# A graph network layer with two normalisations: edges laid over lanes first, spread blank records, and another order of the last stage's end

**Profiler page.** The page is one execution under the profiler, slowest core; times in us unless marked ns, Lnnn a source line. Parts: engine busy times, 40 slices in busy tenths (PEclk is TensorE's granted clock), DMA queues, the critical chain, the costliest instruction groups (busy, mean ns, idle before and its releaser), DMA issues.

```text
span 4671.9 us, 75183 instructions
## 1 busy us (share of the span) xinstructions
PE 3520.4 (75%) x15915; PEld 2554.7 (55%) x15916; DVE 2405.6 (51%) x7105; ACT 1604.7 (34%) x4212; POOL 3409.2 (73%) x3664
## 2 busy tenths in 40 slices
PE   8999999999999999989998544444443555655563
PEld 6555555555555555548887444444443555555452
DVE  6556555565655556542327322222222766666666
ACT  5554545555455554536667211111110000000000
POOL 2777777777777777776764777777777777777775
PEclk9999999999999999999999555555555877777775
DMA  8544444444444444439993111111112534444445
GB/s 248 147 141 139 137 139 139 140 138 142 138 137 140 138 141 139 141 118 301 294 293 98 58 53 53 53 53 53 53 53 80 130 103 107 107 107 106 103 104 90
DMA packets 432969, 590.25 MB, mean 126 GB/s; under 512 B 65472, under 2 KB 349632, under 8 KB 431328
## 3 DMA queue, kind: packets, MB, share of 16 engines
q0 software_dynamic: 128512, 318.04, 22.6%
q1 hardware_dynamic: 304400, 271.57, 20.7%
HBM read 412.14 MB, written 197.28 MB: 130 GB/s over the span
## 4 chain that ended last, share of the span: by engine, by line
POOL 62%; issue 21%; PE 9%; DVE 2%; POOLq 2%; DMA 2%; SPq 1%; ACT 0%; DVEq 0%; ACTq 0%
POOL s_rows L549 16%; POOL arena L602 16%; POOL d_rows L589 15%; POOL arena L541 15%; PE ps L1082 7%; POOLq L318 1%; PE ps L903 1%; DMA arena<-s_rows 1%; DMA arena<-x_half,idx 1%; SPq L412 1%; POOLq L319 1%; DVE stats L1492 0%; DVE arena L1489 0%; DVE arena L1483 0%; PE ps L1138 0%
## 5 line engine op out<-in xcount | busy, mean ns | idle before, releaser
L589 POOL DMA_INDIRECT d_rows<-arena,adr x832 | 804.7, 967 | 298.8 <-issue 251.3
L602 POOL DMA_INDIRECT arena<-x_half,idx x832 | 801.5, 963 | 253.6 <-issue 246.8
L541 POOL DMA_INDIRECT arena<-y_rows,idx x784 | 756.8, 965 | 296.2 <-issue 238.6
L549 POOL DMA_INDIRECT s_rows<-arena,adr x784 | 770.8, 983 | 254.9 <-issue 254.0
L1138 PE MATMUL ps<-agg,arena 128*128 x1664 | 415.2, 428 | 489.6 <-ACT arena L800 483.1
L1008 PE MATMUL ps<-f3s,arena 128*128 128x256 f32 x3136 | 730.1, 386 | 41.2 <-ACT ps L680 36.8
L1190 PE MATMUL ps<-arena 128*128 128x128 f32 x1664 | 334.3, 363 | 505.6 <-DMA arena<-x_half,idx 477.0
L997 PE MATMUL ps<-arena,f2s 128*128 128x512 f32 x1568 | 705.1, 592 | 0.4 <-ACT arena L652 0.4
L1008 PEld LDWEIGHTS ps<-f3s,arena 128*128 128x128 f32 x3136 | 582.2, 190 | 185.1 <-ACT ps L680 98.9
L1402 DVE TENSOR_TENSOR arena<-arena,ps 128x512 f32<-128x512 f32 x392 | 270.0, 689 | 790.3 <-PE ps L1008 786.1
L1138 PEld LDWEIGHTS ps<-agg,arena 128*128 128x128 f32 x1664 | 356.9, 317 | 541.9 <-issue 541.8
(11 more groups left out here) (219 smaller groups left out, 5245.0 us busy)
## 6 DMA issues: line engine op xcount, KB each, us to landing
arena<-s_rows SPq DMA_DIRECT2D x104, 1048.0 KB, 5.7
arena<-d_rows SPq DMA_DIRECT2D x52, 1040.0 KB
arena<-de_rows SPq DMA_DIRECT2D x392, 128.0 KB, 3.8
d_rows<-arena,adr POOLq DMA_INDIRECT x832, 2.3
arena<-x_half,idx POOLq DMA_INDIRECT x832
s_rows<-blank_s SPq DMA_DIRECT2D x98, 131.0 KB, 3.2
arena<-y_rows,idx POOLq DMA_INDIRECT x784, 3.3
s_rows<-arena,adr POOLq DMA_INDIRECT x784
```

Of the source, the lines that this page charges most:

```text
L541: pool.indirect_dma_start(gath[b][:, t, :], None, y_rows, bass.IndirectOffsetOnAxis(ap=idx[b][:, t:t + 1], axis=0)).then_inc(gathered[b], 16)
L549: pool.indirect_dma_start(s_rows, bass.IndirectOffsetOnAxis(ap=adr[b][:, t:t + 1], axis=0), msg[b][:, t, :], None).then_inc(scattered[b], 16)
L589: pool.indirect_dma_start(d_rows, bass.IndirectOffsetOnAxis(ap=adr2[b][:, t:t + 1], axis=0), drow[b][:, t, :], None).then_inc(scattered_d[ ...
L602: pool.indirect_dma_start(gath2[b][:, t, :], None, x1_half, bass.IndirectOffsetOnAxis(ap=idx2[b][:, t:t + 1], axis=0)).then_inc(gathered2[ ...
```

**Timings so far.**

| | before |
|---|---|
| median of 3 runs | 4671.46 us (4670.85 to 4673.03) |
| the profiled execution | 4673.62 us, span 4671.9 us |
| PE busy | 3520.4 us (75%) |
| POOL busy | 3409.2 us (73%) |
| DVE busy | 2405.6 us (51%) |
| ACT busy | 1604.7 us (34%) |
| DMA | 590.25 MB, mean 126 GB/s |
| chain that ended last | POOL 62%, issue 21%, PE 9% |

**Computes.**

```python
d = edge_weight                                    # row, col = src, dst
r = exp(-0.5 * ((d[:, None] - centers) / (abs(widths) + EPS_W)) ** 2) * envelope(d)[:, None]
r = silu(r @ rbf_w1 + rbf_b1) @ rbf_w2 + rbf_b2
W = silu(silu(r @ filt_w1 + filt_b1) @ filt_w2 + filt_b2) @ filt_w3 + filt_b3
agg = segment_sum((x[col] @ node_w + node_b) * W, row)
o = layernorm(x + agg) * ln_g + ln_b
x = layernorm(x + o * sigmoid(o @ gate_w + gate_b))

fwd = segment_sum(d[:, None] * x[col, :128], row) / clip(deg_row, 1)[:, None]
bwd = segment_sum(d[:, None] * x[row, 128:], col) / clip(deg_col, 1)[:, None]
x = layernorm(x + concatenate([fwd, bwd], -1))
```

**Patch.**

1. Edges are laid over lanes first: edge e stands in lane e // 784, tile e % 784. Before it was lane e % 128, tile e // 128.
2. Blank records of `s_rows` name node 6250 + a number of their lane from 0 to 15 (before: all name node 6271), and the 352 pad edges name 22 nodes in turn as `dst`.
3. The last stage's end: ScalarE puts the means of the second half into PSUM banks 4 to 7 (`back_means`), and VectorE adds four blocks at once to `agg` (`merge`). One statistic over 256 features replaces two over 128, but for the last block. Indices and one-hots of the last eight groups have a place of their own. The output goes in four parts (0 to 20, 20 to 40, 40 to 48, 48) in place of eight stores behind three parts.

```diff
+PARTS = ((0, 20, 0), (20, 40, 12), (40, NB - 1, 4), (NB - 1, NB, 1))
+G2 = G1 - RING
...
+        hot_l = [take(GT, P) for _ in range(RING)]
+        idx_l = take(RING * GT).bitcast(i32)
...
-            for c in range(CHUNKS):
-                sp.wait_ge(last_vector, c + 1)
-                sp.wait_ge(last_scalar, c + 1)
-                lo, hi = c * CB, min((c + 1) * CB, NB - 1)
+            for k, (lo, hi, by_vector) in enumerate(PARTS):
+                if by_vector:
+                    sp.wait_ge(last_vector, k)
+                if hi - lo > by_vector:
+                    sp.wait_ge(last_scalar, k + 1)
                 sp.dma_start(out_n[:, lo:hi, :], agg_n[:, lo:hi, :]).then_inc(out_done, 16)
...
             def gather2(g, q, b):
-                hold(pool, idx2_staged, g + 1)
+                last = fixed(g) and g >= G2
+                if last:
+                    hold(pool, last_idx, 1)
+                else:
+                    hold(pool, idx2_staged, g + 1)
...
-            def normalise(c):
-                for j in range(c * CB + VB, min((c + 1) * CB, NB - 1)):
+            def normalise(k):
+                lo, hi, by_vector = PARTS[k]
+                act.wait_ge(last_rstd, k + 1)
+                for j in range(lo + by_vector, hi):
...
+            def back_means(lo, hi):
+
+                for k in range(lo, hi):
+                    if k >= QB:
+                        act.wait_ge(merged, k - QB + 1)
+                    for n in range(k * QB, min(k * QB + QB, NB)):
+                        last = A(ps[:, 4 + k % QB, n % QB * HALF:(n % QB + 1) * HALF],
+                                 acc[:, n * ACW:n * ACW + HALF], ACT.Copy, scale=rdeg[1][:, n:n + 1])
+                    last.then_inc(means_set, 1)
...
-            act.wait_ge(last_rstd, 1)
-            for c in range(CHUNKS - 1):
-                normalise(c)
+            act.wait_ge(degrees_set, 1)
+            back_means(0, 9)
+            normalise(0)
+            back_means(9, QUADS)
+            normalise(1)
             for n in range(NB - SLOTS, NB - 1):
                 forth_out(n)
-            act.wait_ge(last_rstd, 2)
-            normalise(CHUNKS - 1)
+            normalise(2)
             forth_out(NB - 1)
...
-            for f, v in enumerate((-1.0, float(PAD_NODE), 0.0, -1.0)):
+            for f, v in ((0, -1.0), (2, 0.0), (3, -1.0)):
...
+            step(V.tensor_scalar(tpl_s[:, H + 2:H + 3], mask_o[:, 0:1], float(N), None, ALU.add))
...
-            def merge(c):
-
-                for n in range(c * CB, (c + 1) * CB):
-                    rows_of = agg[:, n * H + HALF:(n + 1) * H]
-                    V.scalar_tensor_tensor(rows_of, acc[:, n * ACW:n * ACW + HALF], rdeg[1][:, n:n + 1],
-                                           rows_of, ALU.mult, ALU.add).then_inc(merged, 1)
-                for n in range(c * CB, (c + 1) * CB):
-                    dve.wait_ge(merged, n + 1)
-                    V.bn_stats(half_stats[:, n, 1, :], agg[:, n * H + HALF:(n + 1) * H])
+            def merge(lo, hi):
+
+                for k in range(lo, hi):
+                    n0, n1 = k * QB, min(k * QB + QB, NB)
+                    rows_of = agg_n[:, n0:n1, HALF:H]
+                    dve.wait_ge(means_set, k + 1)
+                    V.tensor_tensor(rows_of, rows_of,
+                                    ps[:, 4 + k % QB, 0:(n1 - n0) * HALF].rearrange("p (n f) -> p n f", f=HALF),
+                                    ALU.add).then_inc(merged, 1)
...
+            def statistics(k):
+                lo, hi, _ = PARTS[k]
+                dve.wait_ge(merged, -(-hi // QB))
                 for n in range(lo, hi):
                     dve.wait_ge(forth_set, n + 1)
-                    last = V.bn_stats(half_stats[:, n, 0, :], agg[:, n * H:n * H + HALF])
+                    last = V.bn_stats(half_stats[:, n, 0, :], agg[:, n * H:(n + 1) * H])
                 step(last)
...
+            sums_back(G1 - 1, 7)
+            dve.wait_ge(addedd, GT * G1)
+            degrees()
+            V.tensor_copy(idx_l, rec[:, G2 * GT:G1 * GT, 1]).then_inc(last_idx, 1)
+            for g in range(G1 - LEAD, G2):
+                hots_forth(g, 0, g % RING)
+            merge(0, 5)
+            for g in range(G2, G2 + 2):
+                hots_forth(g, 0, g % RING)
+            statistics(0)
+            last_roots(0)
+            for g in range(G2 + 2, G1):
+                hots_forth(g, 0, g % RING)
+            merge(5, QUADS)
+            statistics(1)
+            last_roots(1)
+            normalise(1)
+            statistics(2)
+            last_roots(2)
+            normalise(2)
+            last_block()
+            last_roots(3)
+            normalise(3)
...
+    pad_nodes = N + np.arange(P * EC - E) % (NP - N)
...
-        "src": arr(edges(src, PAD_NODE).reshape(EC, P).T), "dst": arr(edges(dst, PAD_NODE).reshape(EC, P).T),
-        "wgt": arr(edges(edge_weight, 0.0).reshape(EC, P).T), "wrow": edges(edge_weight, 0.0)[None],
+        "src": arr(edges(src, PAD_NODE).reshape(P, EC)), "dst": arr(edges(dst, pad_nodes).reshape(P, EC)),
+        "wgt": arr(edges(edge_weight, 0.0).reshape(P, EC)), "wrow": arr(edges(edge_weight, 0.0).reshape(P, EC).T.reshape(1, P * EC)),
```

More of the change, by code:

```diff
@@ L39 @@
 EPS_LN = 1e-5
-VB = 4
+QB = 4
+QUADS = -(-NB // QB)
+PARTS = ((0, 20, 0), (20, 40, 12), (40, NB - 1, 4), (NB - 1, NB, 1))
 SLOTS = 4
@@ L202, in build @@
         hot_f = [take(GT, P) for _ in range(RING)]
+        stats_at = at
         hot_d = [take(GT, P) for _ in range(2)]
         at = half_at
+        hot_l = [take(GT, P) for _ in range(RING)]
+        idx_l = take(RING * GT).bitcast(i32)
+        assert at <= half_at + 2 * CT * DW
+        at = stats_at
         half_stats = take(NB, 2, 6)
@@ L207, in build @@
         last_eps, last_halved, last_newton, last_inv, last_shift = take(NB), take(NB), take(NB), take(NB), take(NB)
-        PARTS = ((0, NB - CB), (NB - CB, NB - 1), (NB - 1, NB))
+        assert at <= stats_at + 2 * GT * P
         at2 = 0
@@ L298, in build @@
         count_steps, mean_steps, merged = sem("count_steps"), sem("mean_steps"), sem("merged")
+        last_idx, degrees_set, means_set = sem("last_idx"), sem("degrees_set"), sem("means_set")
         last_rstd = sem("last_rstd")
@@ L395, in _ @@
             sp.wait_ge(consts, 9)
-            sp.wait_ge(chain, 1)
+            sp.wait_ge(chain, 4)
             sp.dma_start(blank_s, tpl_s[:, :]).then_inc(blanks_out, 16)
@@ L494, in _ @@
             loop(sp, load_back, SC, 2, 2, 0)
-            for c in range(CHUNKS):
-                sp.wait_ge(last_vector, c + 1)
-                sp.wait_ge(last_scalar, c + 1)
-                lo, hi = c * CB, min((c + 1) * CB, NB - 1)
+            for k, (lo, hi, by_vector) in enumerate(PARTS):
[3 more added lines that the diff above has]
+                    sp.wait_ge(last_scalar, k + 1)
                 sp.dma_start(out_n[:, lo:hi, :], agg_n[:, lo:hi, :]).then_inc(out_done, 16)
-            sp.wait_ge(last_vector, CHUNKS + 1)
-            sp.dma_start(out_n[:, NB - 1:NB, :], agg_n[:, NB - 1:NB, :]).then_inc(out_done, 16)
-            sp.wait_ge(out_done, 16 * (CHUNKS + 1))
+            sp.wait_ge(out_done, 16 * len(PARTS))
         @block.gpsimd
@@ L597, in gather2 @@
             def gather2(g, q, b):
-                hold(pool, idx2_staged, g + 1)
+                last = fixed(g) and g >= G2
[3 more added lines that the diff above has]
+                    hold(pool, idx2_staged, g + 1)
                 if not (fixed(g) and g < RING):
                     hold(pool, aggf_mm, GT * g - (RING - 1) * GT + 1)
+                places, at0 = (idx_l, GT * (g - G2)) if last else (idx2[b], 0)
                 for t in range(GT):
@@ L603, in gather2 @@
                         gath2[b][:, t, :], None, x1_half,
-                        bass.IndirectOffsetOnAxis(ap=idx2[b][:, t:t + 1], axis=0)).then_inc(gathered2[b], 16)
-            loop(pool, gather2, G1, RING, RING, 0)
+                        bass.IndirectOffsetOnAxis(ap=places[:, at0 + t:at0 + t + 1], axis=0)
+                        ).then_inc(gathered2[b], 16)
+            loop(pool, gather2, G1, RING, RING, RING)
         @block.scalar
@@ L1188, in sum_forth @@
                 pe.wait_ge(gathered2[b], 16 * GT * q + 16 * GT)
+                hots = hot_l[g - G2] if fixed(g) and g >= G2 else hot_f[b]
                 for t in range(GT):
-                    mm(forth[:, bass.ds(at[t], HALF)], hot_f[b][:, t, :], gath2[b][:, t, :],
+                    mm(forth[:, bass.ds(at[t], HALF)], hots[:, t, :], gath2[b][:, t, :],
                        start=False, stop=False, skip_group_check=True).then_inc(aggf_mm, 1)
@@ L1578, in hots_forth @@
             def hots_forth(g, q, b):
-                if not (fixed(g) and g < RING):
+                last_ring = fixed(g) and g >= G2
+                if not last_ring and not (fixed(g) and g < RING):
                     dve.wait_ge(aggf_mm, GT * g - (RING - 1) * GT + 1)
```

(51 more changed lines are left out.)

**After the run.** Run time went down by 0.73%.

| | before | after |
|---|---|---|
| median | 4672.01 us (4670.85 to 4673.03, 4 runs) | 4638.63 us (4632.73 to 4639.81, 4 runs) |
| ratio | 1 | 0.9927, 95% interval 0.9915 to 0.9939 |
| span of the traced execution | 4671.9 us | 4630.9 us |
| GpSimd busy | 3409.2 us | 3397.0 us |

What follows compares the result with a forecast made beforehand. GpSimd was taken to bound the kernel where the change acts; the last matmul would come some 25 us earlier, but VectorE's remaining work, the store queue to 4649 and a fixed 5.7 us gave 4656 us, 16 us saved, between 4642 and 4665.

Steps and rivals of the forecast that it cites:

- Laying edges over lanes first leaves the first 4,560 us as they are: Start and long gather and scatter stages: transfers are hidden behind GpSimd, so spreading table rows changes nothing there.
- Spread nodes take away the lag of the last gathers: Last stage's end: with 16 nodes the last matmul's lag behind the last gather's issue falls from 14.9 to about 2 us.
- The queue of stores ends near 4649 us, and the fixed end is 5.7 us: Output stores: 42 blocks took 30 us before; parts two and three end near 4649, then 5.7 us, making 4656.
- The seven merges cost GpSimd 12 us: Last stage: seven merges each stretch one gather from 0.94 to 2.63-2.69 us; means through PSUM return about 12 us.
- VectorE, not the gather, ends the kernel: Kernel's end: last matmul near 4632, but VectorE's 57 us from 4576.5 plus waits put its last store at about 4642.
- The strongest other side: Long stages: spread gathers and scatters land slowly and stall GpSimd's buffers; 1% is 41 us, so 4697 us; slower 0.05.

**Why the time fell by twice what was forecast.**

The main cause: gathers that read one row of a table over and over hold the DMA engines, and whatever else is queued on them waits. It happened at the start of the kernel, where the forecast put the gain at nothing, and at its end, where the forecast put it too low. With the layout alone the kernel took 12.5 us less, with the blank and pad records spread alone 14.0 us less, and with both 25.9 us less, of the 35.2 us that the whole change gave on the same chip. The new end of the last stage alone gave 6.9 us.

- **"Laying edges over lanes first leaves the first 4,560 us as they are": wrong, the step that cost the forecast most.** The argument was that GpSimd paces the gathers and hides the transfers, and that holds once stage one is under way, where first and last scatter moved by the same 12 us. It does not hold for the first 16 gathers, which run while SyncE stores the blank records and loads the first groups' distances and envelopes. By the formula of `dst`, the first 2,048 sorted edges name about three rows, so each of these tiles reads a row or a few over and over. With other rows in these 16 gathers and everything else as before (so that the messages of 2,048 edges are others), the first scatter went out at 100.4 us instead of 111.5 and the kernel took 4660.3 us instead of 4673.2. The first scatter waits for all blank stores: the issue of eight of them had taken 15.0 us in the kernel before against 5.7 us after, and that of the two loads behind them 4.5 us against 1.4. So GpSimd stood idle for 16.3 us ahead of its first scatter, and for 4.5 us after the change. The stretches of the kernel before could have warned: from 80 to 100 us the DMA share was 1.00 at 142 GB/s, and in a later stretch, from 2,100 to 2,200 us, 0.98 at 302 GB/s. Here a full share at half the rate meant that the engines were held and not that they moved more data.

- **"Spread nodes take away the lag of the last gathers": right in kind, mis-sized.** The forecast put the last matmul 2 us behind the last gather's issue; it came 5.5 us behind in the kernel after (14.9 before), and 5.8 us with the records alone. The stores make the difference: in the kernel after, groups that landed clear of a large store were summed 1.7 to 1.9 us behind the issue of their last gather, but the two groups whose gathers were under way when the stores of 20 blocks were issued, at 4594.2 and 4613.8 us, 5.7 and 5.5 us (and the one after the first of them 3.5 us).

- **"The queue of stores ends near 4649 us, and the fixed end is 5.7 us": wrong, the other large miss.** Both figures were read from rows in which the reads of one row held the engines. The forecast took 30 us for the stores of 42 blocks; that row holds seven stores with 48 blocks, and the first six, with 42, took 27.3 us. With only the blank and pad records spread, these six took 10.7 us. And from the last store's issue (its start and duration) to the end of the span it took 1.7 us in the kernel after: what looked like a fixed 5.7 us was a backlog of stores, as the engines still moved 339 GB/s from 4,660 us to the end. The Trainium skill says, in Trainium Kernel Development and Optimization, Key Constraints, that transfers issued from the SyncE, ScalarE and GpSimd queues all run on the same 16 DMA engines and interleave; the trace agrees, with SyncE's first six stores at 27.3 us beside GpSimd's gathers of one row and 10.7 us beside gathers of 16.

- **"The seven merges cost GpSimd 12 us": right in kind, a little too large.** The merges are VectorE's additions of the second half's sums to `agg`, in seven series. The forecast counted seven gathers of some 2.66 us; the trace has six of 2.63 to 2.69 us and one of 1.53, which is 11.0 us in all over the usual 0.94. With the new end alone GpSimd's last stage was 10.5 us shorter, and no gather there took over 1.07 us. In times the new end gave 6.9 us alone (1.4 to 10.3 us by the interval of the ratio) and 9.3 us beside the two other parts; these runs don't tell the two apart. The merges have both their operands in SBUF, the additions that replace them one in PSUM. The Trainium skill says, in SBUF — State Buffer, Who interferes with whom, that a VectorE instruction with two SBUF inputs contends with a GpSimd instruction that reads SBUF, and that the order of issue decides which of the two is blocked. The trace agrees for most series: the merges that ended at 4608.29 us left the gather begun at 4606.46, 0.08 us behind the first of them, to end at 4609.12, 0.83 us later. It does not for all: with the records spread alone, two gathers of 0.94 and 0.95 us were issued 0.02 and 1.26 us behind the start of one series, and neither was held.

- **"VectorE, not the gather, ends the kernel": wrong.** VectorE's stretch from the degrees to the normalising of part three was put at 61 us, 57 of work and 4 of waits for ScalarE, and took 57.5 (4563.5 to 4621.0), of which 3.6 were such waits. Then VectorE sat idle for 4.3 us ahead of the last block, for a sum that waited for the last gather's landing. So the gather still ended the chain, 3.5 us later than forecast once the start's 12.5 us are taken off (4623.0 against 4632 less 12.5). That the last block's store, forecast for 4642 us, went at 4628.8, near the 4629.5 which this account gives, is luck: VectorE was earlier and the gather later than forecast by about as much.

- **The strongest other side, gathers and scatters over more rows that land late and stall GpSimd (put at 41 us): it did not occur.** With the layout alone stage one ran from 99.8 to 2085.2 us, within 2 us of the 1984.0 us before.

In the traced execution the span ended 23.8 us ahead of the forecast end of 4654.7 us (4649 and 5.7): 12.5 us are the start, and 10.6 us the stores and the fixed end, since from the last block's store to the end it took 2.1 us and not 12.7. The median lies 6 us above that execution, so by the medians the forecast missed 17.4 us, and which part these 6 us belong to is not known.

What stays open: why one row read 128 times is slow. The runs show that it depends on the rows read, not where in the chip the wait lies. Blank and pad records were changed together, so their shares in the 14.0 us are not shown apart.

**What to carry to other kernels.**

Look for transfers that name one row many times: sorted indices, and padding or blank records that all point to one dummy row. Here they showed as a DMA share near 1 at a low rate, and they hurt where something else needed the engines: the first loads and the last stores. And a rate or a "fixed" tail that is read beside such a stretch is not a rate of the stores: read it where the engines are free, or keep it open in the range.

**What the runs showed of the hardware.**

From 4,620 to 4,634 us, ahead of the stores, the DMA engines of the kernel before were busy at 0.92 while they moved 40 GB/s; with 16 rows in place of one in the blank records they were busy at 0.20 with 53 GB/s, while GpSimd issued 12 gathers in both. Sixteen rows are enough: the sums of these gathers then began 4.9 to 5.1 us apart, GpSimd's own pace of a group, until the stores began, where they had been 6.7 to 7.0 us apart with one row.

An indirect gather on GpSimd that takes 0.94 us by itself took 2.63 to 2.69 us beside six of seven series of VectorE additions with both operands in SBUF (1.91 us a series), and 0.94 us beside additions with one operand in PSUM.
